# First attention: one run of scores and maxima for all four heads, then all turned blocks, then the weighted sum

### Which function is being tuned?

```python
q = q * (1.0 / hd) ** 0.5
scores = jnp.einsum('bhqd,bhkd->bhqk', q, k)
pos = jnp.arange(T)
dist = jnp.clip(pos[None, :] - pos[:, None], -MAX_POS + 1, MAX_POS - 1) + MAX_POS - 1
R = E[dist]
bias = jnp.einsum('bhqd,kqd->bhqk', q, R)
scores = scores + bias
attn = jax.nn.softmax(scores, axis=-1)
out = jnp.einsum('bhqk,bhkd->bhqd', attn, v)
```

### Which lines change?

The lists of TensorE's steps in one window are rebuilt. For the first attention (A) the relative rows come first, then the scores and maxima of all four heads alternating, then the turned blocks of all four heads, then the weighted sum of the window before. Until now two heads' scores, two maxima and the turned blocks of these two heads came first, then the weighted sum, then the same for the other two heads. The list of the second attention stays as it was, and so do all other engines' lists, the rings and the semaphores.

```diff
@@ -836,12 +836,15 @@
                                      ms[:, :, :].rearrange("p s r -> p (s r)").bitcast(F32),
                                      identF[:, :], start=True, stop=True).then_inc(s["pe_full"], 1)
 
-                windows(([(LEAD_REL, 1, relative)] if A else [])
-                        + [(0, 1, scores(0)), (LEAD_MAX, 1, maximum(1, 0)), (0, 1, scores(1)), (LEAD_MAX, 1, maximum(1, 1))]
-                        + ([(0, 1, near_scores(0)), (0, 1, near_scores(1))] if A else [])
-                        + [(-1, 1, weigh(slice(0, HALF) if A else slice(0, HALF // 2), A))]
-                        + [(0, 1, scores(2)), (LEAD_MAX, 1, maximum(0, 0)), (0, 1, scores(3)), (LEAD_MAX, 1, maximum(0, 1))]
-                        + ([(0, 1, near_scores(2)), (0, 1, near_scores(3))] if A else [(-1, 1, weigh(slice(HALF // 2, HALF), True))])
+                first, second = ([(0, 1, scores(n)), (LEAD_MAX, 1, maximum(odd, 0)), (0, 1, scores(n + 1)),
+                                  (LEAD_MAX, 1, maximum(odd, 1))] for n, odd in ((0, 1), (2, 0)))
+                if A:
+                    order = ([(LEAD_REL, 1, relative)] + first + second + [(0, 1, near_scores(n)) for n in range(4)]
+                             + [(-1, 1, weigh(slice(0, HALF), True))])
+                else:
+                    order = (first + [(-1, 1, weigh(slice(0, HALF // 2), False))]
+                             + second + [(-1, 1, weigh(slice(HALF // 2, HALF), True))])
+                windows(order
                         + [(LEAD_TURN, WIN, turn_max)])
 
             @block.vector
```

### What did one profiled run look like?

The page is one execution under the profiler, slowest core; times in us unless marked ns, Lnnn a source line. Parts: engine busy times, 40 slices in busy tenths (PEclk is TensorE's granted clock), DMA queues, the critical chain, the costliest instruction groups (busy, mean ns, idle before and its releaser), DMA issues. The chain is left out here.

```text
span 4734.2 us, 86241 instructions
## 1 busy us (share of the span) xinstructions
PE 4272.2 (90%) x30186; PEld 2258.8 (48%) x30186; DVE 3376.5 (71%) x7298; ACT 2923.3 (62%) x5538; POOL 1418.5 (30%) x1696
## 2 busy tenths in 40 slices
PE   7699999999999999977797869999999999975991
PEld 4355555555555555546565433333333333355661
DVE  6577777777777777737124769999999999945223
ACT  3267777777777777755111218888888888854110
POOL 4444444444444444416003742000000000025005
PEclk9789999999999999988898979999999999987996
DMA  6888888888888888835554762222222222233555
GB/s 199 245 273 266 272 264 268 271 271 269 263 267 270 268 271 272 263 105 184 160 178 135 261 192 57 66 69 70 69 62 70 68 68 63 53 133 114 170 179 153
DMA packets 597660, 846.55 MB, mean 179 GB/s; under 512 B 67895, under 2 KB 477487, under 8 KB 597272
## 3 DMA queue, kind: packets, MB, share of 16 engines
q1 hardware_dynamic: 582776, 805.84, 56.0%
q0 software_dynamic: 12288, 32.80, 2.2%
q10 hardware_dynamic: 2208, 2.90, 0.3%
HBM read 466.57 MB, written 375.41 MB: 178 GB/s over the span
## 5 line engine op out<-in xcount | busy, mean ns | idle before, releaser
L942 ACT ACTIVATE Aa_probs<-Aa_pE 128x512 f32<-128x512 f32 x2048 | 1120.1, 604 | 445.9 <-PE Aa_pE L760 400.3
L864 DVE TENSOR_REDUCE Ba_nm<-Ba_pM 128x1 f32<-128x1024 f32 x1024 | 1236.7, 1222 | 82.1 <-PE Ba_pM L783 74.3
L942 ACT ACTIVATE Ba_probs<-Ba_pE 128x512 f32<-128x512 f32 x2048 | 1112.8, 596 | 162.7 <-PE Ba_pE L737 52.3
L867 DVE TENSOR_REDUCE Aa_mpart<-Aa_pM 128x1 f32<-128x512 f32 x1024 | 704.9, 688 | 399.8 <-PE Aa_pM L795 388.1
L795 PE MATMUL Aa_pM<-attend_k,attend_q 62*128 62x512 f32 (+3 forms) x2688 | 838.3, 396 | 3.5 <-DVE Aa_mpart L874 2.0
L783 PE MATMUL Ba_pM<-attend_k,attend_q 62*128 62x512 f32 x2048 | 759.6, 452 | 26.8 <-DMA attend_q<-q_parts 23.0
L737 PE MATMUL Ba_pE<-attend_q,attend_k 64*128 64x512 f32 x2048 | 749.6, 445 | 0.0
L823 PE MATMUL Ba_pO<-Ba_probs,Ba_vals 128*32 128x256 f32 x8192 | 656.1, 392 | 40.4 <-ACT Ba_probs L942 40.4
L745 PE MATMUL Aa_pE<-attend_q,attend_k 64*128 64x512 f32 (+3 forms) x2048 | 649.0, 376 | 4.4 <-DMA attend_q<-maxima 2.7
L745 PEld LDWEIGHTS Aa_pE<-attend_q,attend_k 64*128 64x128 f32 x2048 | 336.6, 185 | 509.3 <-ACT Aa_probs L942 493.0
L823 PE MATMUL Aa_pO<-Aa_probs,Aa_vals 128*32 128x512 f32 x4096 | 546.0, 605 | 9.6 <-ACT Aa_probs L942 6.9
(11 more groups left out here) (244 smaller groups left out, 4977.4 us busy)
## 6 DMA issues: line engine op xcount, KB each, us to landing
Aa_bias<-relative_rows SPq DMA_DIRECT2D x512, 384.0 KB, 5.7
relative_rows<-Aa_relsb SPq DMA_DIRECT2D x512, 382.0 KB, 5.5
attend_q<-q_parts SPq DMA_DIRECT2D x768, 64.0 KB, 2.9
attend_k<-ka_parts SPq DMA_DIRECT2D x186, 128.0 KB, 5.9
attend_k<-kb_parts SPq DMA_DIRECT2D x186, 128.0 KB, 4.6
q_parts<-Ap_parts SPq DMA_DIRECT2D x32, 512.0 KB, 3.4
attended<-Aa_osb SPq DMA_DIRECT2D x64, 256.0 KB, 6.4
vb<-Bp_vs SPq DMA_DIRECT2D x32, 512.0 KB, 3.5
```

The lines of the kernel that those rows point to most:

```text
L864: nc.vector.reduce_max(nm[:, u % 2, at:at + 1], both, AX.X, negate=True).then_inc(s["max_free"], 1)
L867: nc.vector.reduce_max(mpart[:, u % 2, at, 0:1], first, AX.X).then_inc(s["max_free"], 1)
L942: nc.scalar.activation(probs[:, g % 2, HEADS[n], :], pE[:, at_ring["s", g, n] % RING, :], ACT.Exp).then_inc(s["pe_free"], 1)
```

### What were the times without the change?

| What | Value |
|---|---|
| time, median of 3 | 4733.94 us (4731.19 to 4735.86) |
| profiled execution, its span | 4735.95 us, 4734.2 us |
| TensorE matmul (PE) busy | 4272.2 us, 90% |
| VectorE (DVE) busy | 3376.5 us, 71% |
| ScalarE (ACT) busy | 2923.3 us, 62% |
| exponentials of the first attention (L942) | 2048 in 1120.1 us busy; 445.9 us of ScalarE idle before them, 400.3 of it released by the turned blocks (L760) |
| copies of the relative rows (L950) | 512 in 301.7 us busy |
| between 200 and 1900 us: PE, DVE, ACT busy | 1679.47, 1330.94, 1254.80 us of 1700.00; granted clock 0.98 |

### What happened to the run time?

Run time went up by 2.8%.

The changed kernel took 4873.01 us (4866.11 to 4874.06, four runs), against 4733.85 us before in the same comparison: a ratio of 1.0283, 95% interval 1.0268 to 1.0297. That is 139 us slower, in the direction forecast, but two and a half times the 54 us forecast, and outside the range.

The account below looks back on a forecast made before the run. TensorE was taken to bound the first attention; some 100 us saved in 320 near windows, outweighed by waits for the maxima's ring and ScalarE, together about 0.17 us a window, +54 us: 4788 us, range 4725 to 4850.

Parts of the forecast that it names:

- the 54 us forecast: First attention: net loss of about 0.17 us in each of 320 windows with near blocks, +54 us.
- the fourth maximum must wait until VectorE has reduced the first: Ring of three maxima buffers: fourth maximum starts no sooner than 1.46 us, making the window 4.28 us, 0.1 more than before.
- the fourth score comes only after the copy of the relative rows: Scores' buffers: fourth score waits for ScalarE's 2.8 us of work; windows with fewer blocks take 3.9 us against about 3.7.
- windows without turned blocks stay at ScalarE's 2.8 us: First attention's windows without near blocks: ScalarE's work sets their length, 2.8 us, so no change there.
- The sum: The forecast's reckoning per window; for ScalarE four exponentials of about 0.54 us and a copy of 0.59 us, near 2.8 us.
- The saving of "some 100 us": TensorE, 320 near windows: one stretch of turned blocks and one run of scores and maxima fewer, 0.3 to 0.4 us each.
- The strongest way to the other side: VectorE takes the first maximum up earlier, the fourth does not wait, 0.3 us comes through: near 4660 us; faster 0.2.

### Why the forecast direction was right and the size wrong

The kernel became 139 us slower, from 4733.85 to 4873.01 us. The main cause is two losses of about equal size, both made by where the change puts work in TensorE's list. First, ScalarE's copy of a unit's finished output stands between the second and third exponential of the next unit's first window, and needs the old unit's last weighed sum; the change moved that sum from the middle to the end of this window. With this copy alone moved behind the fourth exponential the changed kernel took 4801.17 us: 72 us. Second, the run of four scores and four maxima is longer than the rings of buffers behind it: three buffers for maxima, and four for scores that the relative rows share. With the fourth maximum also taken out of the run, behind the weighed sum, the kernel took 4732.25 us: another 69 us, and nothing is left of the loss.

The lengths of the windows show what each term of the forecast was worth. A window's length is the distance between the first matmuls of the relative rows in two successive windows, in us, averaged over 29 pairs of units of each trace:

| windows (how many in the stage) | forecast | before | changed | changed, copy late |
|---|---|---|---|---|
| twelve turned blocks (128) | 4.28 | 4.20 | 4.75 | 4.37 |
| four or eight (192) | 3.9 | 3.91 | 3.99 | 3.99 |
| none (192) | 2.8 | 2.78 | 3.08 | 2.97 |

The column for the changed kernel holds the copy's wait and the falls of the clock as well. With the copy late, where both are gone, the windows with turned blocks lost 0.11 us each, some 36 us in all, where 0.17 us and 54 us were forecast; those without lost 0.19 us each, some 37 us, where nothing was forecast (both are products of the table's differences, and together 7 us more than the times show).

- **That the fourth maximum must wait until VectorE has reduced the first was right, and a little undersized.** In a window with twelve turned blocks the fourth starts 1.52 us after the window's start, where 1.46 was reckoned, and the turned blocks 0.43 us later instead of 0.32; the window took 4.41 us where 4.28 was forecast and 4.17 measured before.
- **That the fourth score comes only after the copy of the relative rows was right, but not for the reason given.** The forecast had ScalarE late with its 2.8 us of exponentials and copy, and took windows with fewer turned blocks to grow from 3.7 to 3.9 us. In a window with twelve turned blocks ScalarE was early: it stood idle 0.34 us until the relative rows came, and its copy then ended 1.12 us after the window's start. The fourth score's weight load waited 0.40 us for it, just ahead of the fourth maximum's wait. The windows with fewer blocks ended near the 3.9 us, but they had taken 3.91 before, not 3.7, so they grew by 0.08 and not by 0.2. When the third maximum was set behind the fourth score, 100.2 us of waiting in front of the maxima turned into 98.7 us in front of the scores, and the kernel took 4748.25 us instead of 4732.25: both rings hold the run.
- **That windows without turned blocks stay at ScalarE's 2.8 us was wrong.** With the copy late they went from 2.78 to 2.97 us. The weighed sum had parted their two pairs of maxima; at the end of the window it leaves four in one run there too. With the weighed sum alone moved, the turned blocks left in two stretches and the copy late, they took 2.97 us too.
- **The sum left out ScalarE's copy of the output, and this is the step that failed most.** It put the wait for this copy at nothing, and the runs put it at 72 us. The sum counted only exponentials and the copy of the relative rows as ScalarE's work, and took each engine's list as if it could go on with what was ready. ScalarE's idle time in front of that copy rose from 6.4 us (33 of 64 copies) to 51.7 us (all 64), and fell to 1.2 with the copy moved. In the kernel before, the same move of the copy gave 4744.94 us against 4735.27, no gain: the loss is the change's. With the weighed sum alone moved, the copy's place was worth 54 us (4769.73 to 4715.93). Without the copy's wait the time, 4801.17 us, would have fallen inside the forecast range, but in part by luck: half of the rest came from the windows for which nothing was forecast.
- **The falls of the granted clock were not foreseen.** They come behind the copy's wait in 16 of 30 pairs of units, cost about 25 us of the 72 (an estimate: such pairs took 62.12 us, the others 60.59), and are gone when the copy is late.
- **The saving of "some 100 us" from one stretch of turned blocks fewer did not appear in any kernel.** The forecast itself let the waits eat it. With the weighed sum at the end of the window and the late copy in both, the kernel with one stretch took 4801.17 us and the one with two 4715.93: the merged stretch loses 85 us, since two stretches part the four maxima again. What TensorE would save with deeper rings stays open and was not tried: the kernel already has 4 buffers for scores, 3 for maxima and one for the weighed sum, each 512 fp32 columns. The Trainium skill, "PSUM — Partial Sum Buffer", section "🔬 PSUM: the matmul accumulator", has eight banks of 2 KiB per partition, which these eight would fill; no run here shows it.

The strongest way to the other side had been that VectorE takes the first maximum up early enough for the fourth not to wait. It did not: VectorE began 0.78 us after the window's start, as in the kernel before (0.77), because the matmul set that time.

### What carries over to other kernels?

When a step moves later in one engine's list, look up every other engine's list for the instruction that waits for it, also those that run once per outer loop: here ScalarE stood at a copy of 0.59 us, once in eight windows, with ready work behind it, and that was half of the loss. Count how many buffers a run of like steps needs before its first is given back: here a run of four on a ring of three waited until the consumer had taken up the first (0.78 us after the window's start) and held it (0.69 us), though VectorE was busy only 69% of the time. Work of another kind between such steps is time for the consumer, so a saving from grouping like steps has to be set against it.

### What did the runs show of the hardware that was not expected?

A wait of 0.71 us of TensorE, at the same place in each pair of units, was followed by a stretch at the lower clock in 16 of 30 pairs of the changed kernel, and twelve turned blocks then took 2.80 us instead of 1.53. The kernel with the weighed sum alone moved has the same copy's wait (78.8 us of ScalarE in all), TensorE stands 0.71 us at the same place, and there is no such fall between 280 and 2060 us. With the copy late the wait and the falls are both gone. So in these kernels the falls came only where this wait was, but not everywhere it was; what decides was not isolated.

The same window with twelve turned blocks in two stretches took 3.94 us with the weighed sum behind the second stretch and 4.24 us with it between the two, with the same matmuls; the difference lies in its first run of scores and maxima, 0.67 against 0.97 us. Another such window of the unit took 4.17 us in both kernels. Exponentials that ended later in the kernel before are the likely reason, but this was not isolated. The Trainium skill, "TensorEngine Tiling (Array Packing)", section "Key Properties", states that a change of the tiling mode drains the engine. Both orders have the same number of such changes, so the drains alone do not tell these two apart.
